# A product matmul for two samples in two column tiles, where each sample had its own in one of four

**Profiler page.** How to read it: one execution, slowest core, us unless ns; L and a number is a source line. 1 busy time by engine, 2 the same in 40 slices (tenths; PEclk the granted TensorE clock), 3 DMA queues, 4 the chain that set the end, 5 groups by cost and what they waited for, 6 DMA issues and landing times.

```text
span 395.2 us, 14015 instructions
## 1 busy us (share of the span) xinstructions
PE 355.0 (90%) x6061; PEld 306.9 (78%) x6061; DVE 264.3 (67%) x641; ACT 178.2 (45%) x428; POOL 277.3 (70%) x291
## 2 busy tenths in 40 slices
PE   2776969969699999999999999999999979998897
PEld 1665858858588888888888788888888868887786
DVE  2974798778557779679786878788868843464100
ACT  3895615463533445442626262624453432625333
POOL 7877777777777777777777777777777777776000
PEclk9986689998989999999999999999999987999999
DMA  7993122424231344243242524243424342153230
GB/s 203 258 263 113 47 56 56 91 68 116 65 79 51 90 109 90 57 98 100 56 91 68 120 60 90 69 93 93 92 61 98 93 91 53 52 111 82 48 56 2
DMA packets 62502, 35.49 MB, mean 90 GB/s; under 512 B 51491, under 2 KB 56316, under 8 KB 62432
## 3 DMA queue, kind: packets, MB, share of 16 engines
q1 hardware_dynamic: 52694, 15.44, 18.6%
q0 software_dynamic: 9024, 18.50, 18.0%
q10 hardware_dynamic: 720, 0.66, 0.6%
HBM read 28.81 MB, written 5.76 MB: 87 GB/s over the span
## 4 chain that ended last, share of the span: by engine, by line
PE 43%; POOL 38%; issue 13%; ACT 2%; DVE 2%; DMA 1%; POOLq 0%; ACTq 0%; DVEq 0%
POOL rows L435 34%; PE table_out L481 8%; PE mlp L537 7%; PE table_out L482 7%; PE ring L521 6%; PE mlp L545 5%; PE ring L503 4%; POOL looked_up L435 3%; PE mlp L539 2%; DVE one_hot L741 2%; PE spread_ids L447 1%; DMA rows<-in_tbl,idx 1%; PE mlp L549 1%; ACT ct L632 1%; ACT ct L620 1%
## 5 line engine op out<-in xcount | busy, mean ns | idle before, releaser
L435 POOL DMA_INDIRECT rows<-in_tbl,idx x272 | 261.0, 960 | 82.9 <-issue 82.0
L741 DVE TENSOR_SCALAR one_hot<-spread_ids,row_no 125x256 fp32r<-125x256 f32 (+1 forms) x540 | 209.1, 458 | 12.9 <-PE table_out L482 7.9
L481 PE MATMUL table_out<-one_hot,tab_hi 125*128 125x256 f32 (+1 forms) x536 | 145.0, 305 | 8.3 <-ACT one_hot L615 3.4
L482 PE MATMUL table_out<-one_hot,tab_lo 125*128 125x256 f32 (+1 forms) x536 | 137.6, 291 | 0.0
L481 PEld LDWEIGHTS table_out<-one_hot,tab_hi 125*128 125x128 f32 x536 | 106.9, 199 | 18.1 <-issue 6.5
L482 PEld LDWEIGHTS table_out<-one_hot,tab_lo 125*128 125x128 f32 x536 | 107.2, 200 | 0.1
L759 DVE COPY raw<-ring 123x104 f32<-123x104 f32 x64 | 21.9, 342 | 74.1 <-PE ring L521 71.4
L602 ACT COPY looked_up<-table_out 128x256 f32<-128x256 f32 (+1 forms) x67 | 24.8, 370 | 87.3 <-PE table_out L482 87.3
L521 PEld LDWEIGHTS ring<-ct 128*27 128x27 f32 x4096 | 46.3, 104 | 22.7 <-issue 16.3
L521 PE MATMUL ring<-ct 128*27 128x26 f32 x4096 | 55.3, 192 | 3.9 <-issue 2.1
L620 ACT COPY ct<-ring 128x1024 f32<-128x1024 f32 (+2 forms) x35 | 47.0, 1362 | 25.2 <-PE ring L503 25.2
(11 more groups left out here) (40 smaller groups left out, 175.8 us busy)
## 6 DMA issues: line engine op xcount, KB each, us to landing
z_dram<-raw SPq DMA_DIRECT2D x64, 87.8 KB
rows<-in_tbl,idx POOLq DMA_INDIRECT x272, 2.6
raw<-in_tbl SPq DMA_DIRECT2D x9, 448.0 KB
pairs<-z_dram SPq DMA_DIRECT2D x14, 117.0 KB
pairs<-z_dram SPq DMA_DIRECT2D x7, 104.0 KB
w_sb<-in_W_top SPq DMA_DIRECT2D x1, 702.0 KB
dense_t<-in_dense_cols ACTq DMA_DIRECT2D x5, 128.0 KB, 2.8
w_sb<-in_W_top SPq DMA_DIRECT2D x1, 512.0 KB
```

The costliest lines, as they stand in the source:

```text
L435: pool.indirect_dma_start(gathered_rows(t, f), None, tables[table], bass.IndirectOffsetOnAxis(ap=idx[:, t, table:table + 1], axis=0)).then ...
L481: pe.matmul(table_bank(q), tab_hi[0:CROWS, k, c, :], hot, start=(c == 0), stop=False)
L482: pe.matmul(table_bank(q), tab_lo[0:CROWS, k, c, :], hot, start=False, stop=(c == CHUNKS - 1)).then_inc(one_hot_used, 1)
L741: dve.tensor_scalar(one_hot[:, (q * CHUNKS + c) % OH_BUFS, 0:cols], ids_bank(q)[0:CROWS, q % 2, 0:cols], row_no[0:CROWS, c:c + 1], None, A ...
```

**Old kernel.**

| what | value |
|---|---|
| time, median of 3 runs | 400.21 us |
| profiled execution: its own time, its span | 397.06 us, 395.2 us |
| PE busy, share of the span | 355.0 us, 90% |
| PEld (weight loads) | 306.9 us, 78% |
| POOL | 277.3 us, 70% |
| DVE | 264.3 us, 67% |
| ACT | 178.2 us, 45% |
| granted clock of TensorE, mean | 0.957 |
| chain that ended last | PE 43%, POOL 38%, issue 13% |

**Computes.**

```python
e = jnp.stack([tbl_0[ids[:, 0]], ..., tbl_25[ids[:, 25]]], axis=1)      # 2048 x 26 x 128
combined = jnp.concatenate([e, r_dense_x[:, None, :]], axis=1)          # 2048 x 27 x 128
interact = jnp.einsum('bfd,bgd->bfg', combined, combined)
z = interact[:, _TRIU_I, _TRIU_J]                                       # 351 pairs of a sample
h = jnp.concatenate([z.reshape(2048, -1), r_dense_x], axis=1)           # 2048 x 479
h = jnp.maximum(h @ W_top1 + b_top1, 0.0)                               # 512
h = jnp.maximum(h @ W_top2 + b_top2, 0.0)                               # 256
y = h @ W_top3
```

**Modification.** A product matmul takes the features of two samples as weights (2 x 27 = 54 columns) and 2 x 26 = 52 columns as the moving operand. Of its 54 x 52 results the two diagonal blocks are the products wanted; the two others are products of one sample with another and aren't used. The matmuls go to two column tiles that begin at PSUM partitions 0 and 64, where there were four, at 0, 32, 64 and 96. There are 16 matmuls a unit in place of 32.

```diff
 SBLK = 4
 GROUPS = P // SBLK
 
-PER_TILE = 1
+PER_TILE = 2
 TILE_ROWS = 32 * PER_TILE
 SPLITS = SBLK // PER_TILE
 GROWS = (SPLITS - 1) * TILE_ROWS + PER_TILE * NF
...
 GCOLS = PER_TILE * (NF - 1)
```

**Estimate beforehand.** The prediction took GpSimd's gathers to set the pace up to the last one, then TensorE in the tail from 362.85 us; unit, pause, copy and ring-buffer terms summed to about 0.8 us less: 399.4 us, range 397.8 to 401.6 us.

**Outcome.** Change in run time: -1.1%.

| | executions | median, us | range, us |
|---|---|---|---|
| before, first comparison | 4 | 400.52 | 399.65 to 401.16 |
| after, first comparison | 4 | 395.93 | 394.88 to 398.11 |
| before, beside the experiments | 25 and 29 | 398.30 and 397.58 | 394.13 to 401.46 |
| after once more, beside 29 of those | 12 | 395.86 | 394.12 to 398.08 |

The ratio of after to before was 0.9894 (95% interval 0.9847 to 0.994) in the first comparison and 0.9949 (0.9914 to 0.9985) in the second: the change makes the kernel faster, by half a per cent to one per cent.

A forecast was written before the change was run, and what follows sets the result against it.

The forecast's parts named there:

- GpSimd sets the pace up to the last gather, and TensorE's savings there are given back: Before the tail: 272 successive gathers set the pace; TensorE's savings go into its wait, GpSimd's part ending at 360.3 us.
- A unit goes by columns, about 0.75 us: Last tile's four product units: time follows columns, not instructions (towards 0.45 us); 0 to 0.3 us saved over four.
- The rival in which two column tiles overlap so little that a unit takes 1.4 us: Last tile: tail grows by 2.4 us to 402.6 us; chance of slower by over 0.3% was 0.20.
- The pause comes from the supply of instructions and may shrink by 0.7 of 1.50 us: Last tile's products: unexplained pause in the densest instruction stretch; half as many instructions save 0.7 us on average.
- the sum: All terms of the tail together: about 0.8 us less, giving 399.4 us.
- A copy takes 0.1 us more: Tail, once on the path to the last store: copying 208 elements in place of 104 costs some 0.1 us more.
- a ring buffer: Last tile: the longer copy may hold up a ring buffer by 0.1 or 0.2 us.

**Why the prediction missed the size.**

The main cause of the gain: in the tail TensorE no longer runs out of instructions. The four product units of the last tile stand one behind the other; with one sample a matmul they are 512 instructions (256 for the matmuls and 256 weight loads), worked off at 0.7 to 0.8 us per 128. In every profile of that form, packed so, TensorE stood still inside them, for 1.50 to 2.34 us (1.50 and 1.92 before, 1.90 with the change everywhere but in the last tile, 2.34 with the wait before filled), and work and pause together took 4.62 to 5.22 us. With two samples a matmul they are 256 instructions in 3.48 us, and there was no pause in any of three profiles. The change in the last tile alone took the pause away and reached a mean of 395.93 us, that of the whole change (395.90), against 398.2 us before.

That the pause is a lack of instructions is shown from three sides. With two short runs of large matmuls without use put between the units, in the one-sample form, it went as well: 2.12 us of added work cost 0.15 us in that stretch. It fell in the middle of a unit, where the program waits for nothing. And when 16 instructions (8 for matmuls, 8 weight loads) were added ahead of the products, it came 8 matmul instructions earlier.

The stretch itself is 1.17 us shorter in the first two profiles. Of the 1.8 to 2.3 us by which the executions beside the experiments differ (1.8 us by the executions that the ratios count, 2.3 us by all), the rest has no shown cause.

Point by point:

- "GpSimd sets the pace up to the last gather, and TensorE's savings there are given back": held. Wherever the chain passes through a last gather it began at 359.1 to 360.3 us, whatever the form of the products.
- "A unit goes by columns, about 0.75 us": near, and too low. It took 0.87 us. The four units had 3.15 us of work and have 3.48; a matmul instruction takes 27 ns where it took 12 to 13. The saving of 0 to 0.3 us was a loss of 0.33. In the other profiles of the one-sample form the same work took 2.7 to 2.9 us, so that the loss is rather 0.6 to 0.8 us against those; in two of them the pause was longer by as much (0.4 us). The rival in which two column tiles overlap so little that a unit takes 1.4 us didn't come.
- "The pause comes from the supply of instructions and may shrink by 0.7 of 1.50 us": the mechanism was right and the term too small. It went wholly: 0.8 us more than the sum had. The size could have been bounded: at 12 to 13 ns for a matmul and its weight load 256 instructions are used up in 1.6 us, after the change in 3.5 us, which is longer than 1.6 us and the whole pause of 1.5 us together.
- "A copy takes 0.1 us more": it took 0.18 us more (0.53 against 0.35), and held up nothing that shows in the chain. The prediction's own terms, at their middle and with the 0.1 or 0.2 us for a ring buffer, make 0.6 us and not the 0.8 us that it wrote.
- The step that failed is the base of the sum. The prediction took 0.8 us off the median of 400.2 us, but read all its terms from an execution that took 397.06 us, and put nothing for the 3 us between the two. From the mean of 398.3 us of 64 later executions the same saving gives 397.5 us: 1.9 us of the 3.5 by which the forecast of 399.4 us missed 395.9. Another 0.4 us is the pause term less the longer matmuls (1.17 us saved in the stretch, 0.8 forecast). Some 1.2 us are left.
- For these the clock is one candidate. The profiled execution had no spell of half clock after its last gather; a slower one, of 401.05 us, had two, which cost 2.56 and 1.69 us. The second came right behind the pause. Of four profiles with the pause two had such a spell, of four without it none. If taking the pause away takes away what sometimes follows it, an estimate from these is 1.2 us for the pause less the longer matmuls, and half of 1.69 us for the spell, together 2.0 us, against 1.8 to 2.3 us measured. But this is argued from few profiles, and one run doesn't bear it out: with the pause filled by useless matmuls the mean should by this account have fallen by some 0.7 us, and it was 398.33 us beside 398.20, a difference with a standard error of 0.5 us. So this part stays open.
- The rest of the first difference of 4.6 us is the draw of the executions of before. Its three given times lay within 1.2 us of each other and looked exact; 64 later executions of the same kernel ran from 394.1 to 401.7 us.

What stays open is whether the two-sample form in the other fifteen tiles brings anything. Alone it gave a mean of 396.66 us with the pause still there, 1.6 us lower than before beside it, with an interval of the ratio that includes no change; in the whole change nothing of it was left over beside the last tile's part. The thought that fuller work in the middle shortens the wait for the last gathers and keeps the clock up there isn't borne out: the whole change still showed a wait of 2.22 us there and a spell of lower clock. Earlier, between 319 and 323 us, the form does show. With one sample a matmul in the fifteen tiles TensorE was busy for 1.3 to 2.5 of those 4 us, and in four of five profiles the clock then fell for a while (0.50 to 0.66 on average between 323 and 327 us, and 1.00 in the fifth); with two it was busy throughout, and in none of three did the clock fall (1.00 in each). It is off the path: the last gather of the chain started at 360.32, 360.22 and 359.13 us in three profiles with that spell and at 360.12 us in the one without.

**What to carry to other kernels.**

Where many small matmuls stand one behind the other, count instructions, weight loads included: a pause that no wait explains, late in such a stretch, can be a lack of instructions (here 1.50 to 2.34 us, behind 199 to 207 of 256 matmul instructions). If it lies on the path, fewer and larger instructions gain its length less what they take longer themselves (1.50 less 0.33 us here). A few large ones in between took it away as well (2.12 us of them cost 0.15 us), but gain only if they are work that has to be done anyway. Hold the profiled execution's own time against the median before any term is read from it; if it is faster, ask which stretch of the path could be slower in the others, the granted clock after waits first (here it was 0.50 after waits of 2.22 to 3.94 us in three profiles). Three times that agree don't bound the scatter.

**What the runs showed of the hardware.**

TensorE's instructions came by a DMA queue of their own, to judge by its counts, in packets of 16 KB: 48 packets, 0.79 MB, before, and 32 packets, 0.52 MB, after, for 12122 and 8026 matmuls and weight loads. The 4096 instructions less are 16 packets less: 256 instructions a packet. It held for the two partial changes too: 256 instructions less in the last tile made 47 packets, 3840 less in the other tiles 33. This is the line of that queue in the list of the DMA queues (packets, MB, share) of before:

```profile
q8 instruction: 48, 0.79, 0.8%
```

And of after:

```profile
q8 instruction: 32, 0.52, 0.6%
```

In the stretch of the last products, 371.5 to 380 us, the queue moved two packets before and one after. In the profile of before the first of the two started just before 372.9 us and took 0.9 us; the pause ran from 373.6 to 375.1 us. So there are 1.4 us from the packet's end to the next matmul that no row explains. In all four profiles with the pause it ended 2.3 to 3.0 us after such a packet had started (2.27 and 2.49 us before, 2.43 with the change everywhere but in the last tile, 2.96 with the wait before filled). In the rest of the kernel before, such pauses hardly show: of the 2.1 us in all for which its product matmuls stood without a wait that the profile shows, 1.50 us are this one pause.

The granted clock was halved (0.50 from 363 to 365 us) around waits of 2.22, 2.73 and 3.94 us at the last gathers in three profiles, but not around one of 2.38 us (1.00). From 378 to 381 us it was 0.52 and 0.75 after pauses of 1.92 and 2.34 us in the products, and 1.00 after those of 1.50 and 1.90 us. So in these profiles the length of one wait doesn't decide it, and the kernel before met the lower clock in the tail in one profiled execution (401.05 us) and not in the other (397.06 us).
